# Transposes of the scan as identity products in tiles of 32 columns, shorter warm-up products, and two groups with all linear terms on TensorE

**Trace summary.** One profiled execution on the slowest core, in us unless ns is written; L12 is line 12 of the kernel. 1 busy time (PEld: TensorE's weight loads), 2 busy tenths in 40 slices (PEclk: granted clock), 3 DMA queues, 4 the chain that ended last, 5 costly groups with the idle time before them and its releaser, 6 DMA issues.

```text
span 823.0 us, 47970 instructions
## 1 busy us (share of the span) xinstructions
PE 781.2 (95%) x18722; PEld 565.4 (69%) x18722; DVE 675.6 (82%) x2767; ACT 494.1 (60%) x1350; POOL 264.2 (32%) x435
## 2 busy tenths in 40 slices
PE   4978899999999999999999999999998999999986
PEld 2545566777777777777778777777774557888862
DVE  3789888999899998999999998999984227777757
ACT  1588665766676766766676766766667433332325
POOL 2002223443434253443444353443444431000000
PEclk9999999999999999999999999999999999999998
DMA  6954011111111011111111111111112214222105
GB/s 160 353 183 150 21 49 29 30 49 29 45 36 49 23 49 37 34 48 26 46 37 48 24 49 32 40 48 26 34 38 82 49 44 118 78 74 76 51 1 205
DMA packets 57745, 53.56 MB, mean 65 GB/s; under 512 B 10856, under 2 KB 44520, under 8 KB 57064
## 3 DMA queue, kind: packets, MB, share of 16 engines
q1 hardware_dynamic: 56868, 50.63, 20.8%
q10 hardware_dynamic: 708, 0.33, 0.2%
HBM read 34.15 MB, written 12.58 MB: 57 GB/s over the span
## 4 chain that ended last, share of the span: by engine, by line
PE 81%; DVE 6%; DMA 4%; ACT 2%; issue 2%; SPq 2%; POOL 1%; DVEq 0%; POOLq 0%; ACTq 0%
PE PS L1150 73%; DMA big<-in_w_T 3%; PE PS L1295 2%; PE PS L1349 2%; PE PS L1245 2%; PE PS L1266 1%; DMA W_c<-in_coupling_T 1%; PE PS L1374 1%; ACT wo L545 1%; POOL small L453 1%; DVE big L784 1%; DVE big L1135 1%; DMA x_tok<-in_x 1%; DVE W_x L1128 0%; DVE z L936 0%
## 5 line engine op out<-in xcount | busy, mean ns | idle before, releaser
L1150 PE MATMUL PS<-W_c,tanhT 128*32 128x128 f32 x8192 | 275.4, 275 | 22.3 <-DMA W_c<-in_coupling_T 11.5
L1150 PEld LDWEIGHTS PS<-W_c,tanhT 128*32 128x32 f32 x8192 | 223.3, 110 | 49.3 <-ACT tanhT L704 30.8
L1150 PE MATMUL PS<-W_x,arena 128*32 128x256 f32 (+1 forms) x3088 | 210.6, 381 | 1.4 <-ACT arena L627 1.4
L704 ACT ACTIVATE tanhT<-qT 128x64 f32<-128x64 f32 x510 | 102.2, 247 | 167.2 <-DVE qT L942 165.1
L1150 PEld LDWEIGHTS PS<-W_x,arena 128*32 128x32 f32 (+1 forms) x3088 | 98.0, 110 | 43.4 <-issue 2.2
L453 POOL TENSOR_TENSOR small<-small,minus_half 128x16 f32<-128x16 f32 x32 | 96.9, 3028 | 3.6 <-POOL small L449 2.0
L942 DVE STREAM_TRANSPOSE qT<-z 128x64 f32<-128x64 f32 x384 | 69.6, 218 | 0.0
L1150 PE MATMUL PS<-wo,r1T 128*32 128x512 bf16 x1024 | 67.2, 379 | 0.7 <-issue 0.4
L1150 PE MATMUL PS<-wo,arena 128*32 128x512 bf16 x1024 | 67.0, 379 | 0.0
L936 DVE SCALAR_TENSOR_TENSOR z<-PS,cubic 128x64 f32<-128x64 f32 x256 | 45.5, 219 | 23.6 <-PE PS L1150 20.7
L888 DVE SCALAR_TENSOR_TENSOR cubic<-sq,z 128x128 f32<-128x128 f32 x192 | 54.5, 284 | 12.0 <-ACT sq L538 11.9
(11 more groups left out here) (151 smaller groups left out, 1373.1 us busy)
## 6 DMA issues: line engine op xcount, KB each, us to landing
big<-in_w_T SPq DMA_DIRECT2D x2, 4096.0 KB, 17.9
q_tok<-q_ring SPq DMA_DIRECT2D x256, 16.0 KB, 1.8
x_tok<-in_x SPq DMA_DIRECT2D x64, 64.0 KB, 2.0
x_dram<-x SPq DMA_DIRECT2D x64, 64.0 KB, 1.8
v_dram<-v_tok SPq DMA_DIRECT2D x64, 64.0 KB, 1.6
W_x<-v_dram SPq DMA_DIRECT2D x64, 64.0 KB, 2.2
big<-x_dram SPq DMA_DIRECT2D x16, 256.0 KB, 3.4
out_y<-big SPq DMA_DIRECT2D x16, 256.0 KB, 2.0
```

Source lines behind the costliest of these rows:

```text
L704: nc.scalar.activation(tanhT[:, half(i)], qT[:, half(i)], ACT.Tanh, scale=(IN_SCALE[1:] + [1.0])[stage]).then_inc(S["tanh_ready"], 1)
L1150: return nc.tensor.matmul(o, a, b, start=start, stop=stop)
```

**Old kernel.**

- time, median of 3 runs: 824.21 us (823.78 to 824.28)
- the profiled execution: its time, its span: 824.85 us, 823.0 us
- PE busy: 781.2 us (95%)
- PEld busy: 565.4 us (69%)
- DVE busy: 675.6 us (82%)
- ACT busy: 494.1 us (60%)
- POOL busy: 264.2 us (32%)
- the chain that ended last: PE 81%, DVE 6%, DMA 4%, ACT 2%
- mean granted clock of TensorE: 0.995 of full speed

**Computes.**

```python
def _derivative(q, p, drive, coupling, bias):
    dq = q - q ** 3 / 3.0 - p + drive + tanh(q) @ coupling.T + bias
    dp = EPSILON * (q + ALPHA - BETA * p)
# 64 time steps of Runge-Kutta of 4th order: four derivatives each, one after the other; q clipped
h = bitlinear158(q_trace, w1)          # rms norm, rows quantised to int8, ternary weights
x = x + bitlinear158(gelu(h), w2)
scale, shift = split(emb @ W_emb + b_emb)
xn = rms_norm(x, g_norm) * (1 + scale) + shift
q, k, v = heads(xn @ W_qkv)            # 16 heads of 32; rms norm of q and k
o = softmax(q @ k.T * d ** -0.5) @ v
x = x + quantised_linear(o + o @ W_out, weight, bias)   # fp8, one scale for the whole tensor
```

**Patch.** In `transpose_x2` and `transpose_qk`, the four transposes of 128 x 128 through the whole array become sixteen products of a 128 x 32 piece with the identity, each in a tile of 32 columns of the array (`turn`). `keep_warm` makes four products of 256 columns in tiles of 32 in place of one of 512 columns over the whole array. In the passes 0 and 1 all 16 slots, and not ten of them, add their linear part on TensorE; the counts of the semaphore `rest_ready` follow (`rests_of`).

```diff
--- before.py
+++ after.py
@@ -255,13 +255,20 @@
 
         LINEAR_ON_PE = (2, 3, 4, 5, 6, 7, 8, 10, 12, 13)
 
+        LINEAR_ALL = 2
+
+        def linear_on_pe(kind, s):
+            return kind < LINEAR_ALL or s in LINEAR_ON_PE
+
 
         TERMS_ON_POOL = (0, 1, 5, 6, 9, 10, 14)
 
         def rests_of(n, s):
 
             of_slots = [r for r in range(SLOTS) if r not in LINEAR_ON_PE]
-            return n * len(of_slots) + sum(r < s for r in of_slots)
+            if isinstance(n, int) and n < LINEAR_ALL:
+                return 0
+            return (n - LINEAR_ALL) * len(of_slots) + sum(r < s for r in of_slots)
 
         def slot_of(n, s):
             return n * SLOTS + s
@@ -460,7 +467,7 @@
                     if s not in TERMS_ON_POOL:
                         return
 
-                    if stage < 2 and s not in LINEAR_ON_PE:
+                    if stage < 2 and not linear_on_pe(kind, s):
                         wait(pool, "rest_ready", rests_of(n, s + 1))
                     else:
                         wait(pool, ("lin3a_ready", "lin4a_ready", "lin4_ready", "v2_ready")[stage], step + 1 + stage // 3)
@@ -898,7 +905,7 @@
                         wait(dve, "p_rawed", step + 1)
                         nc.vector.tensor_scalar(p_st[:, :], p_raw[:, :], P_RANGE[1], P_RANGE[0], ALU.min, ALU.max
                                                 ).then_inc(S["p_ready"], 1)
-                    if s in LINEAR_ON_PE:
+                    if linear_on_pe(kind, s):
                         return
                     linear, name = ((v1, "v1_ready"), (lin2, "lin2_ready"), (lin3, "lin3_ready"), (lin4, "lin4_ready"))[stage]
                     wait(dve, name, step + 1)
@@ -1154,7 +1161,8 @@
 
             def keep_warm():
 
-                mm(PS[:, 7, :], ident[:, :], W_c[:, 0, :], True, True)
+                for cols in COLUMNS:
+                    mm(PS[cols, 7, 0:2 * P], ident[:, cols], W_c[:, 0, 0:2 * P], True, True)
 
             def prepare(s):
 
@@ -1208,7 +1216,7 @@
                             wait(pe, "tanh_ready", halves_of(n, s) + 1 + c // 2)
                         for j in range(J):
                             m = mm(ic[B * j:B * j + B, :], tanhT[:, B * c:B * c + B], W_c[:, c, NJ * j:NJ * j + NJ],
-                                   c == 0 and s not in LINEAR_ON_PE, c == KC - 1)
+                                   c == 0 and not linear_on_pe(kind, s), c == KC - 1)
                     m.then_inc(S["ic_ready"], 1)
 
                 def transpose_r1():
@@ -1259,12 +1267,18 @@
                     if end == FC:
                         m.then_inc(S["down_ready"], 1)
 
+                def turn(to, of):
+
+                    for c in range(KC):
+                        for j in range(J):
+                            cols = COLUMNS[j]
+                            m = mm(to[cols, P * c:P * c + P], of[:, P * c + B * j:P * c + B * j + B], ident[:, :], True, True)
+                    return m
+
                 def transpose_x2():
                     wait(pe, "x2_ready", at(n, 2, 1, 1))
                     wait(pe, "hT1_ready", at(n, 2, 1, 1))
-                    for c in range(KC):
-                        m = nc.tensor.transpose(ps_T4[:, P * c:P * c + P], x2[:, P * c:P * c + P], ident[:, :])
-                    m.then_inc(S["x2T_ps"], 1)
+                    turn(ps_T4, x2).then_inc(S["x2T_ps"], 1)
 
                 def project(level, k):
 
@@ -1291,9 +1305,7 @@
                         wait(pe, "r1T_ready", at(n, 1, 1, 1))
                     if down:
                         wait(pe, "hT0_ready", at(n, 2, 1, 1))
-                    for c in range(KC):
-                        m = nc.tensor.transpose(ps_T3[:, P * c:P * c + P], qk_n[:, P * c:P * c + P], ident[:, :])
-                    m.then_inc(S["qkT_ps"], 1)
+                    turn(ps_T3, qk_n).then_inc(S["qkT_ps"], 1)
 
                 for s in range(SLOTS):
                     if rec:
```

**After the run.** The edit cost 0.75% of the run time.

| | before | changed |
|---|---|---|
| time, median (range) | 824.28 us (823.78 to 827.97) | 832.48 us (830.08 to 833.93) |
| ratio, 95% interval | | 1.0075 [1.0053, 1.0097] |
| profiled execution: time, span | 824.85, 823.0 us | 832.48, 830.6 us |
| end of the scan (last new state) in the profile | 618.2 us | 623.9 us |
| a steady group (mean of groups 4 to 14) | 37.15 us | 37.56 us |

The account below looks back on a forecast made before the run. The prediction took TensorE to bound most of the scan, with 81% of the span in the chain of waits. It summed 824.2 + 7 (transposes) - 3 (linear part) - 1 (warm-up) = 827 us, 8 times in 10 between 819 and 834.

Parts of the forecast that it names:

- forecast of the first passes: Groups 0 and 1 and the warm-up: about 3 us less from the linear part, perhaps 1 us less from shorter warm-up products.
- What a set costs: Steady groups: four transposes 0.69 us with the change of form, sixteen products 0.87 us, so 0.18 us more a set.
- The step that it left to inference: Transposes in the scan: a single-precision product is two instructions, a transpose one; sixteen products make 32 instructions, 0.87 us.
- How much of it shows: Three sets in each of sixteen groups: 8.6 us more, some hidden where couplings wait for tanh, 7 us counted.
- the shorter warm-up: First groups: 22 warm-up products halve but partly fill idle time; perhaps 1 us less.
- The term for the linear part: Twelve slots in groups 0 and 1: lose VectorE's 0.28 us addition, gain four identity products in a gap; about 3 us less.
- The other side: Transpose slots set by VectorE and ScalarE hide almost all 8.6 us, first groups give 4 us: 820 us; faster 0.29.
- The fear that TensorE's clock would fall in the first groups: First groups: less TensorE work could let its granted clock fall there, making the kernel slower; no size given.

**Why the direction was right and the forecast of the first passes wrong.**

The forecast was 827 us: 7 us more for the transposes, 4 us less in the first passes. The kernel went from 824.28 to 832.48 us, ratio 1.0075 [1.0053, 1.0097].

**The main cause.** The products in place of the transposes. With them alone the kernel is slower by a ratio of 1.0100 [1.0076, 1.0123], 833.70 against 826.03 us; with everything of the change but them it is 0.9991 [0.9979, 1.0003].

**What a set costs: right but for the way back.** The forecast had 0.69 us for a set of four transposes, with 0.11 us for going over to the full array, and 0.87 us for the sixteen products; it was 0.700 and 0.873 us. The prediction took the instruction count from the profile: four products with `v` are listed as x8, four transposes as x4. The step that it left to inference was shown by a run: with each transpose made as one product over the whole array, on the same four pieces, the eight instructions took 1.09 us instead of 0.58 us, and the kernel 847.85 us against 826.03 us. The tiles of 32 columns only soften that: they avoid the change of form, and 32 short instructions in four tiles take 0.87 us.

The change of form is in the Trainium skill too: TensorEngine Tiling (Array Packing), section Key Properties, says that going to another tiling mode drains the engine. This trace agrees: the eight products ahead of a set took 0.55 us before a set on the full array and 0.43 us before one in tiles of columns. The Trainium skill, TensorEngine Tiling (Array Packing), section Restrictions, says that column tiling switches the transpose mode off for FP32 input; no run here shows that. The Trainium skill, TensorE: Matmul & The Clock Gate, section Terms, calls the transpose mode 4× faster for FP32. On the full array of this kernel the factor was 1.09 / 0.58, about 1.9, and the measurement decides.

**How much of it shows: the size near, the reason wrong.** The forecast was 8.6 us of TensorE's time, of which 7 us show because some of it hides in waits for tanh. Nothing hid: in the steady groups TensorE was busy without a break. A set cost less than counted, because the products behind a set on the full array also took about 0.025 us longer, which the change saves: 0.873 - 0.700 - 0.025 = 0.148 us. Three sets make 0.44 us, and by 0.44 us a steady group grew with the products alone (37.59 against 37.15 us); 48 sets make 7.1 us. So the 7 us fits by luck. With the whole change a group grew by 0.41 us; with only the first passes changed it was 0.04 us shorter than before. Thirteen groups make 5.3 us by the end of the scan, 5.7 us with the products alone. Of the 48 sets, eight stand behind it, in the last three passes of the pipeline, and should cost 1.2 us. From the end of the scan to the first product of attention it took 53.9 us before, 54.6 us with only the first passes changed, 55.5 us with the whole change and 56.3 us with the products alone: 0.9 to 2.3 us more. That is 6 to 8 us, and the timed runs with the products alone give 1.0% of 824 us, 8.2 us, with an interval from 6.3 to 10.1.

**The first passes: the step that failed.** The forecast was 4 us less, 3 us from the linear part on TensorE and 1 us from the shorter warm-up. These parts alone gave 0.1%, 0.7 us, and with an interval that includes nothing at all. The term for the linear part was the one that was sized wrong. In the profiles group 3 of the scan began at 137.4 us before; with the products and the linear part, but the old warm-up, at 136.6 us, 0.8 us earlier instead of 3; with the products and the shorter warm-up, but the old linear part, at 136.7 us; with both and the old transposes at 134.5 us; and with the whole change at 137.9 us. Three things stand behind that.

- The prediction counted what VectorE drops, and not what the new identity products wait for. In the very first slot the coupling no longer starts when its matrix has come, at 11.45 us, but when the drive has been loaded, biased and added on two engines, at 13.26 us; the first state came 1.24 us later. VectorE's addition needed the drive only behind the coupling, the identity products need it ahead of it.
- The remaining gain exists, but smaller than the run-to-run spread of these passes. In the profile of the kernel with only the first passes changed, passes 0, 1 and 2 were 1.39, 1.11 and 1.65 us shorter; less the late start that leaves 2.9 us. But that execution, 822.89 us, was the fastest of ten (up to 826.96 us). Part of the gain in pass 1 goes with the clock: in the profile of before it stood at half for 3.4 us in that pass, and the slot in which it fell took 2.98 us, against 2.45 us in this execution, where it didn't fall.
- The forecast had no term for TensorE's own instructions. In the profile of the changed kernel pass 0 was 3.36 us longer than in that fastest execution, with the same instructions on TensorE: it stalled four times, 5.0 us in all, and each stall ended 1.2 to 1.5 us after a packet of 16 KB with instructions had landed. With warm-ups of eight instructions TensorE needed the first of these packets at 23.4 us; with the old ones of two instructions put back it needed it at 26.0 us and didn't wait.

**The other side and the clock.** The way in which the change could have won, that the products fit into slots whose length other engines set, was not so: from 180 to 610 us PE is busy without a break. The fear that TensorE's clock would fall in the first groups for lack of work decided nothing: in the clock's records, which begin at 16.4 us, it was at half for 3.4 us in the profiled scan before and after the change, at another place (from 88.1 and from 33.5 us). In the changed kernel that was 0.6 us after a stall.

**Open.** Why the packets with instructions came later in the profile of the changed kernel than in that of the kernel with only the first passes changed. The DMA was as busy in both (share 1.04 to 1.05 from 33 to 47 us with the four stalls, 1.03 to 1.06 without). With the old warm-up there was no stall, with the old linear part one long and one short, with both parts of the change once four and once none; one profile each can't tell how often they come. Also open is why the end of the kernel behind the scan took 206.2 us with only the first passes changed, against 204.8 us in the profile of before.

**What to carry to other kernels.**

Before a transpose is replaced by a product with the identity, count instructions in the profile, not calls: in single precision a product was two instructions here and a transpose one, and tiles of 32 columns did not make up for it. What a change of array form costs is read from the groups ahead of it and behind it (0.11 and 0.025 us here); avoiding it could win back no more than that. Short instructions use up the code faster, and TensorE can then wait for the packets that bring it: here for 5.0 us in one profile, listed as "issue", at a time when weight transfers filled the DMA. When work moves to an engine that runs in program order, look at the first time it happens, when its operand has not been made yet.

**What the hardware showed that was not expected.**

TensorE's clock fell after a wait that isn't longer than others that left it alone. In the kernel before:

```profile
88.06 0.66 PE L1150 MATMUL PS<-v,ident 128*32 128x128 f32 x8 [1.64 <-DVE q_raw L936]
88.43 1.98 PE L1150 MATMUL PS<-W_c,tanhT 128*32 128x128 f32 x32
```

and with only the first passes changed, at the same place:

```profile
87.61 0.43 PE L1157 MATMUL PS<-v,ident 128*32 128x128 f32 x8 [1.58 <-DVE q_raw L943]
87.96 1.08 PE L1157 MATMUL PS<-W_c,tanhT 128*32 128x128 f32 x32
```

The granted clock was 1.2 GHz for 3.4 us in the first, and the coupling's 32 instructions took 1.98 us; in the second it stayed at 2.4 GHz, and they took 1.08 us. In both, TensorE had waited for about 1.6 us just before. The place goes with the warm-up: in each of the four profiles with the old one (the kernel before, the two in which only the transposes were replaced, and the changed kernel with the old warm-up) the clock fell at 86.0 to 88.1 us, and in none of the three with the shorter one did it fall there. In two of these three it fell at 33.2 and 33.5 us, within 0.6 us of the end of a stall of 1.6 to 1.7 us; in the third, which had no stall, it didn't fall in the scan at all.
